# Weight-norm squares placed one step earlier, partition sums merged, next norm's statistics spread: a fused attention and FFN kernel

### What does this kernel compute?

```
x: [32, 64, 512]   ctx: [32, 64, 512]   32 query heads, 8 key/value groups, head size 128
xn = layernorm(x)
Q = xn @ Wq.T ; K = ctx @ Wk.T ; V = ctx @ Wv.T          # Wq 4096x512, Wk and Wv 1024x512
probs = softmax(causal(Q K^T / sqrt(128)))               # 4 query heads share a K/V group
x = x + tanh(g0) * ((probs V) @ Wd.T)                    # Wd 512x4096
x = x + tanh(g1) * (layernorm(x) @ dequant(qweight).T + bias)
```

### What does the change do?

The squares of the output weights are taken at the end of step g, for group g + 2 (`squares_d(g + 3)`), in place of in the middle of the step around the second `pT` copy, for group g + 1; only step 0 still has a pair of them in the old place. The columns of `w_ss` are laid out anew, so that the partition sums of a step are two products, of four columns and of two strided ones, in place of six of one column. The four `bn_stats` of the next block's first norm and the operations behind them go in between the `y_part`s of two steps.

```diff
--- before.py
+++ after.py
@@ -210,6 +210,11 @@
 
             return 4 + 6 * s if s < GROUPS else 4 + 6 * (GROUPS - 1) + 2
 
+
+        def squares_before(s):
+
+            return 0 if s == 0 else squares_done(s - 1) + (2 if s >= 3 else 0)
+
         def norm_step(tb):
 
             return 6 if tb == 0 else 4
@@ -533,26 +538,26 @@
                     wait(act, c_ss_ok, c_before)
                 if s == 0:
                     act.wait_ge(wq0_ld[half], 16)
-                wait(act, w_ss_ok, (squares_done(s - 1) if s > 0 else 0) + half)
+                wait(act, w_ss_ok, squares_before(s) + half)
                 act.activation(junk[:, :],
                                raw_q[:, s % 2, 2 * half:2 * half + 2, :, :].rearrange("p h k n -> p (h k n)"),
-                               ACT.Square, accum_out=w_ss[:, half:half + 1]).then_inc(w_ss_ok, 1)
+                               ACT.Square, accum_out=w_ss[:, 4 * half:4 * half + 1]).then_inc(w_ss_ok, 1)
 
             def squares_kv(s, c_before=0):
                 act.wait_ge(wk_ld[s % 2], loads(s))
                 act.wait_ge(wv_ld[s % 2], loads(s))
                 wait(act, c_ss_ok, c_before)
                 for i, raw in enumerate((raw_k, raw_v)):
-                    act.wait_ge(w_ss_ok, (squares_done(s - 1) if s > 0 else 0) + 2 + i)
+                    act.wait_ge(w_ss_ok, squares_before(s) + 2 + i)
                     act.activation(junk[:, 0:D], raw[:, s % 2, :, :].rearrange("p k n -> p (k n)"),
-                                   ACT.Square, accum_out=w_ss[:, 2 + i:3 + i]).then_inc(w_ss_ok, 1)
+                                   ACT.Square, accum_out=w_ss[:, 1 + i:2 + i]).then_inc(w_ss_ok, 1)
 
             def squares_d(s, half):
                 if half == 0:
                     act.wait_ge(wd_ld[(s - 1) % 2], loads(s - 1))
-                act.wait_ge(w_ss_ok, squares_done(s) - 2 + half)
+                act.wait_ge(w_ss_ok, (squares_done(s) - 2 if s < 3 else squares_done(s - 1)) + half)
                 act.activation(junk[:, :], raw_d[:, (s - 1) % 2, 2 * half:2 * half + 2, :].rearrange("p h n -> p (h n)"),
-                               ACT.Square, accum_out=w_ss[:, 4 + half:5 + half]).then_inc(w_ss_ok, 1)
+                               ACT.Square, accum_out=w_ss[:, 3 + 2 * half:4 + 2 * half]).then_inc(w_ss_ok, 1)
 
             def split_ctx(tb, chunks):
                 if 0 in chunks:
@@ -708,11 +713,11 @@
                     squares_kv(g + 2)
                 if ahead:
                     k_part(m)
-                if tb == 0 and g + 1 < GROUPS:
-                    squares_d(g + 2, 0)
+                if n == 0:
+                    squares_d(2, 0)
                 p_transposed(n, 1)
-                if tb == 0 and g + 1 < GROUPS:
-                    squares_d(g + 2, 1)
+                if n == 0:
+                    squares_d(2, 1)
                 av_part(n, 0)
                 av_part(n, 1)
                 if ahead:
@@ -727,8 +732,11 @@
                 if prep:
                     split_wk(g + 2)
                     split_wv(g + 2)
+                if prep:
+                    squares_d(g + 3, 0)
+                    squares_d(g + 3, 1)
                 if g == 2 and tb + 1 < BLOCKS:
-                    ctx_squares(tb + 1, squares_done(g + 2) if tb == 0 else squares_done(GROUPS))
+                    ctx_squares(tb + 1, squares_done(g + 2) + 2 if tb == 0 else squares_done(GROUPS))
                 if call is not None:
                     for t in range(TILES):
                         ln_hi(TILES * call + t, g == 0)
@@ -1094,14 +1102,17 @@
                         ffn_zero(t0 + j)
                     if prep:
                         split_wq(g + 2, j)
+                    if g == norm_step(tb) - 2 and tb + 1 < BLOCKS and j in (1, 2):
+                        ln_bn(NORMS.index((1, tb + 1)), j - 1)
+                    if g == norm_step(tb) - 1 and tb + 1 < BLOCKS:
+                        if j < 2:
+                            ln_bn(NORMS.index((1, tb + 1)), 2 + j)
+                        elif j == 2:
+                            ln_stats(NORMS.index((1, tb + 1)))
                     if n == GROUPS:
                         ffn_weight(j)
                 if n == GROUPS:
                     ffn_rows()
-                if g == norm_step(tb) - 1 and tb + 1 < BLOCKS:
-                    for t in range(TILES):
-                        ln_bn(NORMS.index((1, tb + 1)), t)
-                    ln_stats(NORMS.index((1, tb + 1)))
             last = len(NORMS) - 1
             ln_stats(last)
             rstd_here(last, 10)
@@ -1298,13 +1309,19 @@
                 pe.wait_ge(w_exp_ok, w_before)
                 norm_sum(4, [c_ss[:, i:i + 1] for i in range(2)]).then_inc(c_nm, 1)
 
-            def weight_norms(cols, ready, c_before=0):
+            def weight_norms(first, last, ready, c_before=0):
 
                 pe.wait_ge(w_ss_ok, ready)
                 wait(pe, c_exp_ok, c_before)
-                for col in cols:
-                    last = norm_sum(col, [w_ss[:, i:i + 1] for i in ((0, 1), (2,), (3,), (4, 5))[col]])
-                last.then_inc(w_nm, 1)
+                halves = [c for c in (0, 3) if first <= c <= last]
+                done = pe.matmul(pp[:, first:last + 1], ones[:, :].to_broadcast([P, P]), w_ss[:, first:last + 1],
+                                 start=True, stop=not halves)
+                if halves:
+                    at = slice(halves[0], halves[-1] + 1, 3)
+                    more = slice(4 + halves[0] // 3, 5 + halves[-1] // 3)
+                    done = pe.matmul(pp[:, at], ones[:, :].to_broadcast([P, P]), w_ss[:, more],
+                                     start=False, stop=True)
+                done.then_inc(w_nm, 1)
 
             def warm_up(count):
 
@@ -1315,7 +1332,7 @@
             pe.wait_ge(const_ok, 1)
             pe.wait_ge(seed_ok, 4)
             warm_up(WARM_UP[0])
-            weight_norms((0,), 2)
+            weight_norms(0, 0, 2)
             pe.wait_ge(w_exp_ok, 1)
             warm_up(WARM_UP[1])
             for t in range(TILES):
@@ -1323,16 +1340,16 @@
             q_unit(0, 0)
             ctx_norm(0, 1)
             q_unit(0, 1)
-            weight_norms((1, 2), 4, 1)
+            weight_norms(1, 2, 4, 1)
             q_unit(0, 2)
             q_unit(0, 3)
             k_unit(0)
             v_unit(0, range(TILES // 2))
             pe.wait_ge(w_exp_ok, 2)
-            weight_norms((0,), 6)
+            weight_norms(0, 0, 6)
             v_unit(0, range(TILES // 2, TILES))
             pe.wait_ge(w_exp_ok, 3)
-            weight_norms((1, 2, 3), squares_done(1))
+            weight_norms(1, 3, squares_done(1))
 
             for n in range(STEPS):
                 g, tb, m = n % GROUPS, n // GROUPS, n + 1
@@ -1372,7 +1389,7 @@
                 if ahead:
                     v_unit(m, range(TILES // 2, TILES))
                 if tb == 0 and g + 1 < GROUPS:
-                    weight_norms(range(4) if g + 2 < GROUPS else (3,), squares_done(g + 2))
+                    weight_norms(0 if g + 2 < GROUPS else 3, 3, squares_done(g + 2))
                 if g == 3 and tb + 1 < BLOCKS:
                     ctx_norm(tb + 1, scale_count(g + 2, 0) if tb == 0 else scale_count(GROUPS, 3))
                 y_unit(n, 0)
```

### Where does the old version spend its time?

One profiled execution on the slowest core, in us unless ns is written; L12 is line 12 of the kernel. 1 busy time (PEld: TensorE's weight loads), 2 busy tenths in 40 slices (PEclk: granted clock), 3 DMA queues, 4 the chain that ended last, 5 costly groups with the idle time before them and its releaser, 6 DMA issues.

```text
span 1110.1 us, 20245 instructions
## 1 busy us (share of the span) xinstructions
PE 1043.2 (94%) x8054; PEld 589.1 (53%) x8054; DVE 717.6 (65%) x1347; ACT 487.9 (44%) x937; POOL 238.3 (21%) x242
## 2 busy tenths in 40 slices
PE   5899999998999999999999999999999999999974
PEld 3455545554455555455555555555555555555532
DVE  6856666567667666665566676656567656655567
ACT  5756674684624334244435323254433532333322
POOL 1535564457513110110002110110000300000012
PEclk9999999999999999999999999999999999999987
DMA  7746545432462342333222443322233233331101
GB/s 265 235 144 248 202 145 168 142 124 98 130 210 79 132 148 100 114 115 114 90 78 82 171 153 114 115 81 63 105 115 115 96 115 114 115 115 58 58 19 57
DMA packets 64251, 137.10 MB, mean 124 GB/s; under 512 B 5408, under 2 KB 38176, under 8 KB 53536
## 3 DMA queue, kind: packets, MB, share of 16 engines
q1 hardware_dynamic: 64160, 135.81, 35.8%
HBM read 93.85 MB, written 25.17 MB: 107 GB/s over the span
## 4 chain that ended last, share of the span: by engine, by line
PE 79%; DVE 9%; ACT 5%; issue 3%; POOL 0%; DVEq 0%; ACTq 0%; POOLq 0%
PE pa L1127 34%; PE py L1127 30%; PE av L1234 5%; PE ps L1201 3%; PE py L1284 3%; PE pp L1217 2%; PE av L1269 1%; DVE sc L838 1%; DVE row_max L842 1%; DVE sc L844 1%; ACT junk L537 1%; DVE sc L855 1%; DVE q L798 1%; ACT pT L636 1%; ACT junk L547 1%
## 5 line engine op out<-in xcount | busy, mean ns | idle before, releaser
L1127 PE MATMUL pa<-xT,wq 128*128 128x512 f16 x1536 | 347.3, 380 | 7.9 <-DVE q L798 5.2
L1127 PE MATMUL py<-wd,att 128*128 128x512 f16 x1536 | 351.4, 381 | 0.9 <-ACT att L643 0.9
L1127 PEld LDWEIGHTS pa<-xT,wq 128*128 128x128 f16 x1536 | 144.2, 98 | 180.3 <-issue 20.9
L1127 PEld LDWEIGHTS py<-wd,att 128*128 128x128 f16 x1536 | 149.0, 99 | 164.8 <-issue 5.2
L877 DVE SCALAR_TENSOR_TENSOR xacc<-py,f_y,xacc 128x512 f32<-128x512 f32 x128 | 96.1, 750 | 160.8 <-PE py L1127 160.8
L598 ACT ACTIVATE q<-pa 128x512 f16<-128x512 f32 x128 | 75.7, 592 | 248.2 <-PE pa L1127 248.2
L643 ACT ACTIVATE att<-av 128x256 f16<-128x256 f32 x256 | 80.9, 385 | 160.7 <-PE av L1234 160.3
L868 DVE SCALAR_TENSOR_TENSOR att<-av,att 128x256 f16<-128x256 f32 x256 | 93.5, 416 | 78.7 <-ACT att L643 78.6
L798 DVE SCALAR_TENSOR_TENSOR q<-pa,q 128x512 f16<-128x512 f32 x128 | 87.4, 683 | 20.6 <-ACT q L598 20.6
L1127 PE MATMUL pa<-wv,cT 128*128 128x128 f16 x1536 | 96.2, 219 | 0.0
L1127 PEld LDWEIGHTS pa<-wv,cT 128*128 128x128 f16 x1536 | 89.8, 98 | 0.9
(11 more groups left out here) (110 smaller groups left out, 1103.2 us busy)
## 6 DMA issues: line engine op xcount, KB each, us to landing
wq<-kept_q SPq DMA_DIRECT2D x24, 1024.0 KB, 7.9
wd<-kept_d SPq DMA_DIRECT2D x24, 1024.0 KB, 4.8
v_dup<-v_nat SPq DMA_DIRECT2D x128, 128.0 KB, 2.4
raw_d<-in_wdT SPq DMA_DIRECT2D x8, 1024.0 KB, 8.4
kept_q<-wq SPq DMA_DIRECT2D x8, 1024.0 KB, 8.8
kept_d<-wd SPq DMA_DIRECT2D x8, 1024.0 KB, 4.8
raw_q<-in_wqT SPq DMA_DIRECT2D x7, 1024.0 KB, 5.3
wk<-kept_k SPq DMA_DIRECT2D x24, 256.0 KB, 7.7
```

What stands on the lines that cost most here:

```text
L1127: last = pe.matmul(out, stationary(a, i), moving(b, i), start=(i == 0 and (a, b) == PASSES[0]), stop=(i == count - 1 and (a, b) == PASSES[ ...
```

### How fast was the old version?

| | |
|---|---|
| time, median of 3 runs | 1109.43 us (1109.42 to 1110.96) |
| profiled execution: its own time / its span | 1111.87 us / 1110.1 us |
| TensorE (PE) busy | 1043.2 us, 94% |
| VectorE (DVE) busy | 717.6 us, 65% |
| ScalarE (ACT) busy | 487.9 us, 44% |
| GpSimd (POOL) busy | 238.3 us, 21% |
| mean granted TensorE clock | 0.986 |
| chain that ended last, by engine | PE 79%, DVE 9%, ACT 5%, issue 3% |

### What was expected?

TensorE was taken to bound the kernel. Gains of 5.0 + 0.8 + 4.3 + 0.3 + 6.0 = 16.4 us, less about half a microsecond, gave 1093.5 us, between 1088.5 and 1099.0.

### What happened to the run time?

New time over old: 0.9845, so faster.

The changed kernel takes 1092.36 us (median of 4 runs, 1090.95 to 1093.97) against 1109.43 us: the ratio is 0.9845 with a 95% interval of 0.9828 to 0.9862, so 17.1 us or 1.5% less. Its profiled execution took 1090.95 us, with a span of 1089.2 us.

A forecast was written before the change was run, and what follows sets the result against it.

The forecast's parts named there:

- The square ahead of the copy: First pass, ScalarE's second pT copy: starts about 1.0 us earlier in steps 1 to 5, 5.0 us; rest of wait stays.
- the allowance: Step 6, ScalarE's second pT copy: 0.8 us allowed for taking the output-weight square out of the way.
- The new place: End of step, ScalarE: 6.60 us idle, two squares with their reads about 2.5 us, so they cost nothing.
- way to a slower end: Step's end: moved squares wait for the weight load, Q copy 3 to 4 us late in six steps; about 1115 us.
- The partition sums: TensorE's stream: twelve records become four, 0.9 us in steps 0, 1, 2, 4 and 5 (4.3 us); start about 0.3 us.
- the reason why step 3 gains nothing: Step 3, partition sums: the context's sum waits for VectorE anyway, so nothing is gained.
- The statistics: TensorE's waits of 2.8 us once and 3.3 us over two later steps: spreading between output parts gains about 6.0 us.
- half a microsecond for VectorE's fuller stretches: VectorE, statistics spread between output parts: about half a microsecond taken off the summed gain of 16.4 us.

### Why was the prediction right in direction and size, and where its terms were off?

The prediction was 1093.5 us (1088.5 to 1099.0), and 1092.36 us was measured. The main cause of the gain is that TensorE waits less for other engines: for ScalarE's copy of the transposed probabilities (`pT`), which stood behind a square in six steps of the first pass, 6.2 us, and for VectorE's scores, which stood behind the statistics of the next norm in three steps, 7.6 us. A third, smaller part is TensorE's own time for the partition sums, 3.5 us in four steps. Each is what the kernel loses when this one part alone is undone, by the lengths of the steps (there are 32, from step 0 to step 31, and each is taken from its first score product to that of the next). The three add up to 17.3 us. The stretch from the first scores of step 0 to those of step 31 became 17.6 us shorter, 991.5 us in place of 1009.1 us. By whole runs the kernels with the squares, the statistics or the sums put back were 1.1%, 0.9% and 1.2% faster than the kernel before (ratios 0.9891, 0.9906 and 0.9883), the changed kernel 1.5% (0.9845); the intervals of about 0.2% either way are too wide to size the parts closer than to some 2 us.

- **The square ahead of the copy.** The prediction said that a square of the output weights stands ahead of the copy, that taking it away gives 1.0 us in each of steps 1 to 5 and 0.8 us in step 6, and that the rest of the wait stays. This held: the wait went from 1.76 to 0.73 us in steps 1 to 5, and with only the squares put back these steps were 1.02 to 1.04 us longer. That is the time from the start of the square to the start of the copy, 163.87 to 164.91 us in step 3 before; the copy began while ScalarE's read of the square's sum was ending. In step 6 the allowance was a little small: the wait listed there before was 0.84 us, but the step was 1.01 us longer with the squares put back. In the 0.73 us that stay, ScalarE has no idle time listed between a square of the Q weights and this copy, and the squares of the K and V weights lie in that stretch; step 6, which has no such squares, has no wait left. No run takes those squares away, so that they are the cause is read from the trace alone. The price of a square fits the Trainium skill, "ScalarE: Activation LUTs", section "What ACT_TABLE_LOAD costs": an ACTIVATE with immediate scale and bias takes 186 ns and 0.833 ns per element; an estimate from this for 1024 elements is 1.04 us. The trace agrees, with 1.04 to 1.07 us.
- **The new place is free.** The prediction took the end of the step, where ScalarE waited 6.60 us for TensorE, as costing nothing. With two more squares of the same size there, 2.2 us more in each of six steps, no step got longer, not even the one in which ScalarE had no idle time left and its next copy of Q came 0.2 us later. The prediction's way to a slower end was that the moved squares wait for the load of the output weights and hold back ScalarE's next copy of Q. It did not come: no square of the output weights waited for a load, and ScalarE still idles 4.37 us behind them.
- **The partition sums: the price was right, the gain in step 0 was not all seen.** The prediction had 0.9 us in five steps (0, 1, 2, 4 and 5) and 0.3 us at the start, 4.6 us in all. The price per step is right: with the sums alone taken apart again, steps 1, 2, 4 and 5 were 0.88 us longer, 3.5 us together. So is the reason why step 3 gains nothing. There a further sum, that of the context, waits until VectorE has made the exponents from the sums ahead of it, and this wait grew from 0.35 us before to 1.18 us:
```profile
169.99 0.58 PE L1291 MATMUL pp<-c_ss,ones 128*128 128x1 f32 x4 [0.35 <-DVE w_exp L749]
```
In step 0 the part from the first `av` product (probabilities times V) on, where the sums lie, fell from 14.76 to 13.87 us and was 14.77 us with the sums taken apart, so the price holds there too. But the part ahead of it was 0.36 us longer than before (22.93 in place of 22.57 us), and step 0 as a whole only 0.53 us shorter. Why that part moved is not shown, and what the sums give at the start isn't either.
- **The statistics were under-sized.** This is the step of the prediction that missed by most: 6.0 us, read from the two rows of waits of the score products (2.8 and 3.3 us), where the three steps were 7.6 us longer with the statistics alone put back. The wait of one instruction was taken for the whole loss. Late scores delay the softmax behind them, and TensorE pays again at its third Q product, 0.5 us in step 6 and 0.3 us in step 12, which is listed under another line. The prediction also took off half a microsecond for VectorE's fuller stretches. What shows of them is about 0.3 us: in step 6 the second scores still come 3.56 us after the first, where other steps have 3.29 us. The 7.6 us already contain this.
- **The nearness of the whole is partly luck.** By the lengths of the steps the statistics were 1.6 us too small (2.1 us with the half microsecond taken off), the squares 0.4 us too small, and the sums 0.2 us too large in steps 0 to 5. That leaves the steps about 2 us better than forecast, and the whole came within 1.1 us. The interval of the measured ratio is 1.9 us wide either way, so the time of the whole could not have told these terms apart.

Not explained by the change is that the end of the profiled execution, from the first scores of step 31, took 58.3 us in place of 60.8 us. This stretch in the kernel before and then in the changed one (columns: stretch, length, busy time of PE, PEld, DVE, ACT and POOL, then PEclk, DMA share, GB/s):
```profile
1049.26:1110.10 60.84, 38.35 (x225) 18.81 (x223) 43.00 (x77) 13.88 (x26) 11.05 (x8) 0.80 0.14 52
```
```profile
1030.90:1089.20 58.30, 35.35 (x225) 18.36 (x223) 42.81 (x77) 13.80 (x26) 11.05 (x8) 0.85 0.15 54
```
The program there is the same (225 records of products in both), but TensorE was busy 3.0 us longer in the execution before, at a mean granted clock of 0.80 in place of 0.85. The other kernels stand in nearly the same order: 59.4 and 59.5 us at 0.83 (squares put back, squares doubled), 60.1 us at 0.79 (statistics put back) and 60.3 us at 0.80 (sums apart). So this part goes with the granted clock of the single execution. That it has nothing to do with the change is an inference from six executions, one of each kernel.

### What carries over to other kernels?

When a chain leaves the busiest engine once per step, look for work in that chain that has a later deadline, and move it to where its own engine waits for the busiest one: here 1.0 us of squares moved gave 1.0 us per step, and in the new place even twice the work lengthened no step. Merge small products in the busiest engine's stream, but not where a wait stands right behind them: there the time saved turned into that wait. Size a late engine's cost by the length of the step in which it is late and not by the first wait in the list, since the delay is paid again further down.

### What did the runs show of the hardware?

A partition sum of four columns took TensorE no longer than one of a single column: two records of 0.34 us together (step 3) against 0.33 us in step 6 of the changed kernel.
```profile
261.83 0.33 PE L1317 MATMUL pp<-w_ss,ones 128*128 128x1 f32 x2
```
With six products of one column in a step in place of two wider ones, the step was 0.88 us longer, which is 0.22 us for each of the four more. So here the price lies in the number of products. Each float32 product appears as two records, and its weight load, all ones, as two of 190 ns (median), where float16 weight loads of the same 128x128 take 98 ns on average. The Trainium skill, "TensorE: Matmul & The Clock Gate", section "Weight-path perf modes — Fast Weight Load (FWL) and DoubleRow", says that the fast weight load is used only for weights that are not FP32. The two durations fit this; no run here changes the type of the weights alone.

The granted clock falls in step 3, with and without the change. Windows of two microseconds, before:
```profile
168.00:170.00 2.00, 1.65 (x20) 1.60 (x17) 1.90 (x7) 0.65 (x2) 0.00 (x0) 1.00 0.96 352
170.00:172.00 2.00, 2.00 (x11) 1.15 (x12) 0.76 (x7) 0.00 (x0) 0.00 (x0) 0.90 0.86 285
172.00:174.00 2.00, 2.00 (x7) 0.64 (x5) 0.00 (x0) 0.00 (x0) 0.00 (x0) 0.50 0.68 159
174.00:176.00 2.00, 2.00 (x11) 1.03 (x10) 0.75 (x1) 0.67 (x3) 0.00 (x0) 0.74 0.07 15
```
and after:
```profile
162.00:164.00 2.00, 0.82 (x11) 0.77 (x8) 1.58 (x6) 0.60 (x1) 0.00 (x0) 1.00 0.89 250
164.00:166.00 2.00, 2.00 (x9) 0.91 (x9) 0.65 (x5) 0.00 (x0) 0.00 (x0) 0.61 0.99 395
166.00:168.00 2.00, 2.00 (x6) 0.71 (x5) 0.00 (x0) 0.00 (x0) 0.00 (x0) 0.54 0.86 213
```
In both the clock falls from 1.00 (2.4 GHz) towards 0.50 (1.2 GHz): to 0.50 in the window from 172 us before, and to 0.54 in the one from 166 us now. What TensorE did ahead of it was the wait for the copy (1.76 us before, 0.73 us now), the products behind it with the short sums, and the wait for the exponent (0.35 us before, 1.18 us now). Steps 1, 2, 4 and 5, which have the same wait for the copy and the same sums but neither the context's sum nor the wait for the exponent, show a mean granted clock of 1.00 in both kernels. The first twelve `py` products of step 3 took 4.15 us before and take 4.44 us now, against 2.75 us at the full clock. Taking away waiting and sums ahead of this place thus did not avoid the slow stretch; part of what was saved came back as a longer wait for the exponent. What would avoid it was not tried.
